# Two FFNs around an attention, 8 cores: another order of loads, products, squares and bank copies

### Which function is being tuned?

```python
def ternary_quantize(w):                     # weights become scale * {-1, 0, 1}
    scale = max(mean(abs(w)), 1e-5)
    return scale * clip(round(w / scale), -1, 1)

def quantized_relu2(x):
    x = square(relu(x)); xmax = max(max(x, axis=-1), 1e-5)
    return round(x / xmax * 255) / 255 * xmax

def ffn(x):                                  # c_fc, c_proj: 2048 x 8192
    h = quantized_relu2(einsum('bsd,dh->bsh', x, ternary_quantize(c_fc)))
    return einsum('bsh,dh->bsd', h, ternary_quantize(c_proj))

def attn(x):                                 # over channels e, f, not positions
    q, k, v = x @ Wq, x @ Wk, x @ Wv
    w = softmax(einsum('bse,bsf->bef', q, k) / 8, axis=-1)
    return einsum('bef,bsf->bse', w, v) @ Wo

x = x + 0.5 * ffn(layernorm(x))
x = x + attn(layernorm(x))
x = x + 0.5 * ffn(layernorm(x))
```

### What does the change do?

- u loads from tile 16 on go to a ring of buffers of their own, three in the first FFN (vl 0 to 2) and seven in the last (SyncE issues three ahead and then a fixed distance ahead of use); two before.
- dve_z is moved ahead and act_square and dve_round_a one step behind, on the other side of the bank copies or additions; in the plain products of the first FFN the square comes one tile step after dve_z and the rounding up to two steps after.
- dve_tq, the weight differences of the second product, goes from four successive steps to four spread ones; the bank maxima of mm1 come two steps later; rounding of the second weight starts one pair earlier, and the loads of its pieces and of w1d slabs stand elsewhere in the queue; a w1d slab's load waits for its own stores.
- The layer norm of the first 1024 rows, done before the second products of A and stored to and read from yd, is done in A's last two pairs (act_norm1_early) from rows of x1d read back (xr).
- The layer-norm work of the second 1024 input rows stands at other slabs of mm1 (LN_SLABS).
- The loads of acw (sp_rx) in the last FFN go one by one to earlier and other places.

The diff, cut to its core:

```diff
@@ -132,12 +144,33 @@
...
-PER_SLAB2 = (4,) * 12 + (6, 4, 5, 1)
+PER_SLAB2 = (5, 3) * 6 + (6, 3, 6, 1)
+NUL = 16
+LN_SLABS = (2, 5, 8, 11)
...
+def z_steps():
+
+    return [i2 * 8 + t for i2 in range(16) for t in spread(PER_SLAB2[i2], 8)]
+
+
+def w2_items(blocks, m):
+
+    if m // 2 + 1 >= 2 * blocks:
+        return (0,) * 7
+    return (2, 1, 1, 1, 2, 1, 1) if m % 2 == 0 else (2, 2, 2, 1, 0, 0, 0)
+
...
@@ -230,15 +264,18 @@
...
     sS = [at(f"sS{i}", [128, 16 * 256], FP16, o)
-          for i, o in enumerate((O_W, O_W + 8 * KB, O_Q))]
+          for i, o in enumerate((O_W, O_Q, O_W + 16 * KB))]
...
-    yst = [at(f"yst{i}", [128, 2048], FP16, o) for i, o in enumerate((O_MB, O_US + 2 * KB))]
+    xr = [at(f"xr{i}", [128, 2048], F32, o) for i, o in enumerate((O_MB, O_Z))]
+    vl = [at(f"vl{i}", [128, 1024], FP16, o)
+          for i, o in enumerate((O_UL, O_UL + 2 * KB, O_US + 4 * KB, O_W + 8 * KB, O_W + 10 * KB,
+                                 O_W + 12 * KB, O_W + 14 * KB))]
...
@@ -850,28 +890,24 @@
...
+    def act_norm1_early(se, t):
+
+        if t == 0:
+            se.wait_ge(s_lc, 2)
+            se.wait_ge(A.vpe, 14 * 6)
+        se.wait_ge(s_xr[t % 2], 16 * (t // 2 + 1))
+        se.activation(out=ynat(t), in_=xr[t % 2][:], func=AF.Identity, bias=col(V_NB + t),
+                      scale=col(V_RS + t)).then_inc(s_yn, 1)
...
@@ -926,34 +962,33 @@
...
-            if s == 5:
-                act_xmax_spread(se, F, 0)
 
             def fill(q, s=s):
                 nonlocal v, p, k2
-                if 6 <= s < 14 and q in (1, 4):
+                if s == 4 and q == 4:
+                    act_xmax_spread(se, F, 0)
+                if 6 <= s < 14 and q == 2:
                     act_square(se, F, v)
-                    v += 1
-                if first and q in (0, 1, 2, 3, 4) and p < 64:
+                    act_square(se, F, v + 1)
+                    v += 2
+                if first and q in (0, 3, 4, 5, 6) and p < 64:
                     act_mean(se, 128 + p, 1, p)
                     p += 1
-                if first and s == 15 and q < 4:
-                    for k in (2 * q, 2 * q + 1):
-                        act_round2(se, k)
-                    for k in (2 * q, 2 * q + 1):
-                        act_sign2(se, k)
-                    k2 = 2 * q + 2
+                if first and s >= 14 and q >= 3:
+                    act_round2(se, k2)
+                    act_sign2(se, k2)
+                    k2 += 1
 
             act_w1_pair(se, F, n, fill)
         if first:
+            steps = z_steps()
...
-                at_tc = spread(PER_SLAB2[i2], 8)
                 for t in range(8):
-                    if t in at_tc:
+                    if i2 * 8 + t - 1 in steps:
                         act_square(se, F, v)
                         v += 1
...
                     if i2 == 15 and t == 6:
                         act_ln1(se, 0, 0)
-                if i2 == 15:
-                    act_norm1(se, 0, 0)
             act_ln1(se, 0, 1)
-            act_norm1(se, 0, 1)
         pairs = 4 * len(F.blocks())
+        late = 0
+        early = 0
         for m in range(pairs):
             if not first and m == 2:
...
             if not first and m == 4:
                 act_xmax_spread(se, F, 1)
-            todo = w2_items(F, m)
+            todo = w2_items(len(F.blocks()), m)
 
             def squares(q):
-                nonlocal v
-                for _ in range(todo[q]):
+                nonlocal v, late, early
+                for _ in range(late):
                     act_square(se, F, v)
                     v += 1
+                late = todo[q]
+                if first and m >= 6 and q >= 3:
+                    act_norm1_early(se, early)
+                    early += 1
 
             act_w2_pair(se, F, m, squares)
             if first and m % 4 == 3:
                 act_ln1(se, 1, m // 4)
-                act_norm1(se, 1, m // 4)
+                act_norm1(se, m // 4)
 
     def act_conv(se, n, wait):
 
@@ -1217,12 +1255,13 @@
 
     def dve_w1_pair(ve, F, n, fill):
 
+        fill(0)
         for k in range(3):
             for xy in range(2):
                 dve_w1_add(ve, F, n, 2 * k + xy)
             for xy in range(2):
                 dve_w1_max(ve, F, n, 2 * k + xy)
-            fill(k)
+            fill(k + 1)
         for xy in range(2):
             dve_w1_max(ve, F, n, 6 + xy)
 
@@ -1252,9 +1291,10 @@
         g = 4 * pr + q
         slot = g % TQ
         if q == 0:
-            ve.wait_ge(s_sign2, 8 * (2 * pr + 2))
+            ve.wait_ge(s_sign2, 8 * (2 * pr + 1) + 4)
             x, y = b12, b11
...
@@ -1306,19 +1346,25 @@
         ve.drain()
 
     def dve_z(ve, F, v):
-        ve.wait_ge(F.ul[v % 2], 16 * ((F.v0 + v) // 2 + 1))
+        if v < NUL:
+            ld = ul[v % 2]
+            ve.wait_ge(F.ul[v % 2], 16 * ((F.u0 + v) // 2 + 1))
+        else:
+            k = len(F.vl)
+            ld = vl[(v - NUL) % k]
...
@@ -1473,44 +1518,40 @@
...
 
             def fill(q, s=s):
                 nonlocal v
-                if s == 13 and first and q == 2:
+                if s == 1 and q == 3:
+                    dve_xmax(ve, F, 0)
...
-                if 6 <= s < 14 and q in (0, 1):
-                    dve_z(ve, F, v)
-                    if q:
-                        dve_round_a(ve, F, v - 1)
-                    v += 1
-                if 6 <= s < 14 and q == 2:
-                    dve_round_a(ve, F, v - 1)
-                if s == 15 and not first:
+                if 6 <= s < 14:
                     if q == 0:
-                        dve_s(ve, F, 0, 0)
-                        dve_s(ve, F, 0, 1)
-                    if q == 1:
-                        dve_s(ve, F, 0, 2)
-                        dve_s(ve, F, 0, 3)
...
+                    if q >= 2:
+                        dve_round_a(ve, F, v)
+                        v += 1
+                if s == 15 and not first and q < 2:
+                    dve_s(ve, F, 0, 2 * q)
...
 
             dve_w1_pair(ve, F, n, fill)
         dve_out_scale(ve, 0)
-        rv = v
+        held = []
         if first:
+            steps = z_steps()
             for i2 in range(16):
                 kp, dp = i2 // 4, i2 % 4
                 if i2 == 1:
@@ -1518,50 +1559,59 @@
...
-                at_tc = spread(PER_SLAB2[i2], 8)
                 for tc in range(8):
-                    if tc in at_tc:
+                    step = i2 * 8 + tc
+                    if held and held[0][1] <= step - 2:
+                        dve_round_a(ve, F, held.pop(0)[0])
+                    if step in steps:
+                        if len(held) == 2:
+                            dve_round_a(ve, F, held.pop(0)[0])
                         dve_z(ve, F, v)
+                        held.append((v, step))
                         v += 1
-                    if tc - 1 in at_tc:
-                        dve_round_a(ve, F, rv)
-                        rv += 1
-                    if i2 % 2 and tc < 4:
-                        dve_tq(ve, i2 // 2, tc)
-                    if i2 == 15 and tc in (5, 6):
-                        dve_s(ve, F, 0, tc - 5)
+                    if i2 % 2 == 0 and tc == 6:
+                        dve_tq(ve, i2 // 2, 0)
+                    if i2 % 2 and tc in (1, 3, 5):
+                        dve_tq(ve, i2 // 2, (tc + 1) // 2)
+                    if i2 == 15 and tc == 6:
+                        dve_s(ve, F, 0, 0)
                     dve_ev2(ve, kp, dp, tc)
...
                         if tc == 7:
+                            dve_ln1_stats(ve, 1, 4)
+                            dve_s(ve, F, 0, 1)
+                            dve_s(ve, F, 0, 2)
+                            dve_s(ve, F, 0, 3)
                             dve_ln1_chain(ve, 0, 0)
-                            dve_ln1_stats(ve, 1, 4)
                             dve_ln1_chain(ve, 0, 1)
...
-        for m in range(4 * len(F.blocks())):
+        blocks = len(F.blocks())
+        held = 0
+        for m in range(4 * blocks):
...
-            todo = w2_items(F, m)
-            for e in range(14):
-                dve_w2_ev(ve, F, m, e)
-                if e % 2:
-                    for _ in range(todo[e // 2]):
-                        dve_z(ve, F, v)
-                        dve_round_a(ve, F, v)
-                        v += 1
-                    if m % 2 and rr + 1 < 2 * len(F.blocks()):
-                        if e == 7:
-                            dve_s(ve, F, rr + 1, 0)
-                            dve_s(ve, F, rr + 1, 1)
-                        if e == 11:
-                            dve_s(ve, F, rr + 1, 2)
-                            dve_s(ve, F, rr + 1, 3)
+            todo = w2_items(blocks, m)
+            for i in range(7):
+                dve_w2_ev(ve, F, m, 2 * i)
+                dve_w2_ev(ve, F, m, 2 * i + 1)
+                for q in range(held):
+                    dve_round_a(ve, F, v - held + q)
+                held = todo[i]
```

(176 more changed lines are left out.)

208 lines of the change are left out of this document (94 added, 114 removed).

### What did one profiled run look like?

The page is one execution under the profiler, slowest core; times in us unless marked ns, Lnnn a source line. Parts: engine busy times, 40 slices in busy tenths (PEclk is TensorE's granted clock), DMA queues, the critical chain, the costliest instruction groups (busy, mean ns, idle before and its releaser), DMA issues.

```text
span 5642.3 us, 59628 instructions; the slowest of 8 cores (5598.0 to 5642.3 us)
## 1 busy us (share of the span) xinstructions
PE 4706.2 (83%) x20780; PEld 2075.8 (37%) x20780; DVE 2215.2 (39%) x2870; ACT 1746.4 (31%) x2081; POOL 314.7 (6%) x484
## 2 busy tenths in 40 slices
PE   0088879787888686899999999999998887788989
PEld 0033334333333232344444444444443333333333
DVE  1156553344667444422212011443343344444442
ACT  4533326554666212121121111123333321111110
POOL 0011111010000000000000000001110100000000
PEclk9999989888999898999999999999999998897778
DMA  9977759756666746440222122833332344544443
GB/s 296 294 257 240 234 196 304 259 187 215 208 210 209 238 144 200 168 153 30 75 75 80 70 89 85 231 132 113 119 125 98 124 172 154 179 159 170 159 173 126
DMA packets 287752, 951.89 MB, mean 169 GB/s; under 512 B 121952, under 2 KB 122080, under 8 KB 218336
## 3 DMA queue, kind: packets, MB, share of 16 engines
q1 hardware_dynamic: 238816, 759.30, 41.8%
q0 software_dynamic: 48640, 188.77, 8.8%
HBM read 734.07 MB, written 188.74 MB: 164 GB/s over the span
## 4 chain that ended last, share of the span: by engine, by line
PE 63%; DMA 11%; DVE 10%; ACT 7%; issue 6%; SPq 2%; DVEq 1%; ACTq 0%; POOLq 0%
PE ps L406 21%; PE ps L516 15%; DMA ul<-uw_d 6%; PE ps L447 4%; PE ps L637 4%; PE ps L689 4%; PE ps L673 4%; PE ps L622 4%; PE ps L658 4%; DMA wp<-cfc 2%; PE ps L599 2%; ACT qs L727 2%; DVE zz L1320 2%; DVE sq L1245 2%; PE ps L343 2%
## 5 line engine op out<-in xcount | busy, mean ns | idle before, releaser
L516 PE MATMUL ps<-wu,aP 128*128 128x512 fp8e4 x3072 | 747.5, 408 | 118.9 <-DVE acw L1415 101.4
L516 PE MATMUL ps<-wu,sS 128*128 128x512 fp8e4 x2304 | 579.3, 417 | 206.0 <-ACT sb L828 206.0
L406 PE MATMUL ps<-yTA,w 128*128 128x512 f16 x3072 | 688.0, 382 | 33.5 <-DMA w<-w1d 18.7
L833 ACT ACTIVATE zz<-zz 128x1024 f32<-128x1024 f32 x256 | 270.3, 1056 | 1227.4 <-DVE zz L1320 1023.0
L406 PE MATMUL ps<-tT,w 128*128 128x512 f16 x2304 | 549.0, 398 | 101.7 <-ACT sb L785 101.1
L447 PE MATMUL ps<-qs,aP 128*128 128x512 fp8e4 x2048 | 466.7, 392 | 105.0 <-ACT qs L758 103.7
L343 PE MATMUL ps<-yTA,qs 128*128 128x512 f16 x2048 | 469.3, 393 | 86.9 <-ACT qs L727 86.9
L516 PEld LDWEIGHTS ps<-wu,aP 128*128 128x128 f16 x3072 | 315.9, 103 | 542.1 <-issue 311.4
L1175 DVE TENSOR_TENSOR sb<-ps,sb 128x512 f32<-128x512 f32 x288 | 196.6, 688 | 745.7 <-PE ps L406 745.4
L406 PEld LDWEIGHTS ps<-yTA,w 128*128 128x128 fp8e4 x3072 | 301.9, 98 | 403.7 <-issue 47.6
L516 PEld LDWEIGHTS ps<-wu,sS 128*128 128x128 f16 x2304 | 239.9, 105 | 541.0 <-issue 371.8
(11 more groups left out here) (135 smaller groups left out, 4214.4 us busy)
## 6 DMA issues: line engine op xcount, KB each, us to landing
wu<-w2d SPq DMA_DIRECT2D x168, 1024.0 KB, 5.1
wp<-cfc SPq DMA_DIRECT2D x124, 1024.0 KB, 9.5
w<-w1d SPq DMA_DIRECT2D x48, 1792.0 KB, 8.6
wp<-cpj SPq DMA_DIRECT2D x64, 1024.0 KB, 6.9
wp<-cpj SPq DMA_DIRECT2D x128, 512.0 KB, 4.9
wst<-watt SPq DMA_DIRECT2D x64, 1024.0 KB, 5.7
uw_d<-us POOLq DMA_DIRECT2D x192, 256.0 KB, 7.4
ul<-uw_d SPq DMA_DIRECT2D x192, 256.0 KB, 5.1
```

The source lines that it names most:

```text
L406: ins = te.matmul(bank(b), slab[:, o:o + 128], moving(op, c), start=(fresh and c == 0), stop=(c == 7), skip_group_check=True)
L516: ins = te.matmul(bank(b), held(op, c, xy), wu[F.wulot(wi)][:, c * 512:(c + 1) * 512], start=(fresh and c == 0), stop=(c == 15), skip_grou ...
L833: se.activation(out=zz[v % 2][:], in_=zz[v % 2][:], func=AF.Square, bias=0.0, scale=1.0).then_inc(F.z2, 1)
```

### What were the times without the change?

| | before |
|---|---|
| time, median of 3 runs (range) | 5634.77 us (5622.18 to 5917.72) |
| profiled execution: its time, span of its slowest core | 5643.86 us, 5642.3 us |
| TensorE / VectorE / ScalarE busy, share of the span | 83% / 39% / 31% |
| TensorE busy 290 to 1070, 1070 to 1650, 1650 to 2200 us | 666.24 of 780, 465.84 of 580, 415.91 of 550 us |
| one product of u (dve_z), square, rounding | 1220, 1056, 690 ns each |
| load of a u tile: issue to landing | 5.1 us |

### What happened to the run time?

New time over old: 0.8794, so faster.

The changed kernel takes 4951.78 us (median) against 5634.77 us. Executions in which the cores of one die were granted a lower clock than the others are left out of all comparisons: that leaves 4945.59 to 4954.54 us against 5622.18 and 5634.77 us, a ratio of 0.8794 with a 95% interval of 0.8764 to 0.8824. Where a split into waits and clock matters, both traces are read on core 2 (mean granted clock 0.942 before, 0.985 after; the slowest core before, core 7, had 0.928).

The account below looks back on a forecast made before the run. The prediction took TensorE to bound the kernel but be kept waiting, mostly by ScalarE's copies and VectorE's additions before the second products. It summed 5635 - 230 - 70 - 75 = 5260 us, range 5140 to 5400.

Parts of the forecast that it names:

- waits before the second products: Second products of both FFNs, L516: three quarters of 307.4 us of TensorE's waits for copies and additions go, 230 us.
- waits before the pairs of first products and the second plain products: L406 and L447: a third of 204.8 us of waits goes, 70 us, as copies and weight differences are only reordered.
- clock: TensorE's busy time: Fewer pauses raise the granted clock: 45 us in the last 942 us, 30 us in the first FFN, 75 in all.
- The loop in the second products: Both FFNs' second products: u load lands, VectorE multiplies, ScalarE squares, only then the bank copy frees TensorE; copy waits 206.0 us.
- the greater number of buffers: u loads in the second products get three to seven buffers in place of two; part of the 230 us term.
- only reordered: At L406 and L447 copies and weight differences only change order, so a third of 204.8 us was taken, 70 us.
- difference between 253 and 216 ns a product: Product time in the last 942 us against attention; all of it over 3118 products is 115 us, 45 us taken there.
- The store of normalised rows: First FFN, behind the bank copies: a store in the chain, 13.32 us, which the change takes off this place.
- The rival: One load queue starves L406 and L447, their 204.8 us double, norm reads delay copies, clock stays low: about 5760 us; chance 0.05.

Follow-up runs that it names:

- the four orders back: Changed kernel with plain copies for transposing loads, plus late u loads, old orders in second and first products, bank maximum in step: 5449.04 and 5465.09 us.

### Why the direction was right and the size wrong

The forecast was 5260 us (5140 to 5400), the time is 4952. The main cause of the gain was named rightly: TensorE waited for other engines, and those waits gave 538 of 682 us on core 2, most of them before the second products of both FFNs. But every term was sized too low. On core 2, whose span fell by 682 us as the median did by 683, the sum of the forecast and the traces stand against each other like this:

| term | forecast gain, us | measured on core 2, us |
|---|---|---|
| waits before the second products | 230 | 307 (348.7 to 41.6) |
| waits before the pairs of first products and the second plain products | 70 | 167 (245.6 to 78.2) |
| waits before the first plain products | none | 64 (85.3 to 21.6) |
| clock: TensorE's busy time | 75 | 137 (4640.7 to 4503.4) |
| wait before the kernel's first product | none | 7 (256.3 to 249.5) |
| sum | 375 | 682 |

- **The loop in the second products.** The prediction told it as a chain: late u load, product, square, and only then the bank copy for which TensorE waits. That is the largest part: with the loads late and the order old again, and all else as changed, the kernel took 5211.77 us against 4915.68, 296 us more. What the prediction did not see is that the chain closes on itself, so that one cut does nearly all: late loads alone cost 79 us, the old order alone 26. A u load waited behind a weight load, that for a product, the product for a copy, the copy for a square, the square for the u load. Either cut opens the loop. The prediction credited the greater number of buffers. Alone they do not shorten the wait: with the new buffers kept but the loads late and the old orders back, VectorE waited 292.8 us for u tiles in the last stage (264.0 before the change, 15.9 after), though no load waited for a free buffer there any more (92.8 us before). Whether the earlier place would do without them was not tried.
- **Three quarters of the waits before these products** was too careful: 307 of 349 us went, and 25.1 of what is left are waits for w2 loads.
- **A third of the waits of the first products and the second plain products** (70 of 205 us) is the step that failed by its reasoning: "only reordered" was taken to mean "mostly kept". This is the largest shortfall, 167 us in place of 70. In the pairs of first products a square that waits for VectorE's product, itself behind VectorE's additions, stood between the bank copies. In the kernel before, on core 2, the square waited 9.59 us and TensorE 5.18 us for the copies behind it:

```profile
4323.98 1.06 ACT L833 ACTIVATE zz<-zz 128x1024 f32<-128x1024 f32 x1 [9.59 <-DVE zz L1320]
4324.94 1.07 ACT L785 ACTIVATE sb<-ps 128x512 f32<-128x512 f32 x2
...
4325.66 5.26 PE L406 MATMUL ps<-tT,w 128*128 128x512 f16 x16 [5.18 <-ACT sb L785]
```

With the old order put back there the wait for copies is 99.7 us, with the new one 3.8. Most of these 167 us are in the pairs (137.3 to 14.2 us); the second plain products fell from 108.3 to 64.0.

- **The first plain products were left out of the sum**, put at nothing without a reason. Their wait of 85.3 us, for ScalarE's sign step, which follows VectorE's rounding, fell to 20.7 (to 21.6 with 0.9 us for VectorE). With the bank maximum in step with its relu again, and the rest of that stage as changed, the wait is 87.6 us and the stage 545.5 us, not 451.5. The maximum stands in VectorE's order ahead of the next weights' rounding and waits for the relu of its bank: VectorE waited 188.6 us for relus in the kernel before, 189.4 with the maximum put back in step, and 6.1 in the changed kernel, two steps later. With its share of the clock, the stage gained 103 us.
- **The clock** was taken at 75 us and gave 137. The mechanism was right: with 142 us of pauses and nothing else added in one stage, the same products took 64 us longer, at a granted clock of 0.92 for 0.99. What failed is where it was looked for. In the last FFN's second products core 2 gained 56 us of busy time, forecast 45; in the first FFN 60, forecast 30; in the last FFN's first products 20, forecast nothing. Nor was all of the forecast's difference between 253 and 216 ns a product due to pauses: it was read on core 7 (mean granted clock 0.928), which took 251 ns over this whole stage, where core 2 (0.942) took 232. After the change core 2 takes 217 ns (778.88 us for 3596 products). The Trainium skill, "TensorE: Matmul & The Clock Gate", section "HAM oscillation — how this bites in real kernels", says that waits which lower the clock make each stretch after them start slow. This case agrees: where pauses alone were added, 32 products after a pause of 4.43 us took 9.30 us, without one 7.07.
- **The store of normalised rows** that the prediction found in the chain was real but small: with late u loads, the old orders and the bank maximum all put back, and the late norm kept, the pairs of second products of the first FFN took 532.7 us, before 548.7. At most some 16 us of the gain are left for it.
- **The rival** (one queue with ring slots starves the weight loads of the first products and the second plain products, their 204.8 us double, the clock stays low, about 5760 us) did not come: waits for w1d loads before the first products fell from 17.5 to 6.3 us on core 2; only those for w2 loads before the second products rose, from 10.6 to 25.1. Its price was also added up wrongly: if the ring's saving is cancelled and 204.8 us come on top, 5635 us become about 5840.

Of the 674 us gained between the stages, 512 return when late loads, the two old orders and the bank maximum are put back. Not settled by a run: 43 us in the second plain products, where weight differences are spread and the square comes later (their wait for ScalarE fell from 107.0 to 64.0 us on core 2), 70 us in the last stage, and 49 us spread over the other four. For the 70 us the trace points to the loads of acw, now issued earlier: VectorE waited 89.7 us for them before, 14.0 us with these loads as changed and the four orders back. That is argued from the trace, not shown.

### What carries over to other kernels?

Where an engine waits a little in every round, follow the wait through all queues until it comes back to itself: a load that is queued behind one that waits for TensorE is part of TensorE's own loop once the next product waits, by whatever route, for what it brings, and one cut, by place in the queue or by order on an engine, can open it; measured cuts of one loop do not add (79 and 26 us alone, 296 together). Do not discount waits that are "only reordered": name for each the instruction that stands in front in program order, and count it whole if the change moves it away. Price pauses of TensorE above their length: here 142 us of them cost 205.

### What did the hardware show that was not expected?

Where pauses alone were added, 32 of them of about 4.4 us each lowered the mean granted clock of a stage from 0.99 to 0.92, that is, towards the lower of the two levels (2.4 and 1.2 GHz) for part of the time: 32 products took 8.75 or 9.30 us after a pause and 7.07 us otherwise. In the kernel before, without any added copies, the same 32 products took 8.75 us after a pause of 4.33 us. With the pauses gone, the stages of pairs ran at 0.95 to 1.00, although DMA carried more (0.65 of its time in the last stage, 0.49 before) and TensorE was busy for 98% of that stage (778.88 of 793.50 us).
